# Routed experts in blocks of two 64-row halves instead of blocks of 128 rows

### What is the reference?

```python
# T = 2048 tokens, H = 256, I = 176, E = 64 experts, TOP_K = 8
scores = sigmoid(x @ gate_w.T)
group_scores = sum(top_k((scores + bias).reshape(T, 8, 8), 2))     # 4 of 8 groups are kept
topk_idx = top_k(where(kept, scores + bias, 0), 8)
topk_w = scores[topk_idx] / sum(...) * 2.5
rw = zeros(T, E).at[:, topk_idx].add(topk_w)
expert_out[e] = silu(x @ Wg[e].T) * (x @ Wu[e].T) @ Wd[e].T
routed = einsum('eth,te->th', expert_out, rw)
out = routed + shared(x)
```

### What does the change do?

Lists are rounded up to 64 rows instead of 128. A block is still 128 rows, but its two halves may belong to different experts. At most 320 halves are needed, so 160 blocks run. Each product of a block becomes two: rows 0 to 63 of the block go to output partitions 0 to 63, rows 64 to 127 to partitions 64 to 127, each with its own weights. The second half's weights are first copied into a buffer of their own: gate and up (128 x 704) by VectorE two blocks ahead, down (88 x 512) by ScalarE one block ahead. The routing weight is read in two operations of 64 rows. At the start of a pass of 16 blocks VectorE loads three tables instead of one, ScalarE one instead of none.

```diff
-NBLK = T * TOPK // P + E0
-NRUN = NBLK - 1
+HALVES = 2
+HR = P // HALVES
+NHALF = T * TOPK // HR + E0
+NBLK = NHALF // HALVES
+NRUN = NBLK
+COPY_AHEAD = 2
...
+            wguB = s("wguB", [P, 2, DC, GU])
+            wdnB = s("wdnB", [IC, 2, 2, D])
...
 # ScalarE
+            def second_dn(slot, i, n):
+                act.wait_ge(c_g[n % XS], 16 * (turn(i, n, XS) + 1))
+                act.copy(wdnB[:, n % 2, :, :], wdn[:, bass.ds(slot, 1), :, :].rearrange("p s c n -> p (s c) n")).then_inc(c_dnB, 1)
...                                     # in c_step, behind the eviction of block j-1
+                if inside(j + 1):
+                    second_dn(regs["slot"][n], i, n + 1)
...
+            def load_slots(j):
+                regs["slot"] = table(act, slot_row[:, HALVES - 1, :], j + 1, BLOCKS, NSH, NSH + WSLOT - 1)
...
 # TensorE
+                pe.wait_ge(c_guB, j + 1)
                 for c in range(DC):
-                    last = mm(ps[:, 2 + n % 2, 0:GU], xT[:, n % 2, c, :], wgu[:, bass.ds(slot, 1), c, :], c == 0, c == DC - 1)
+                    mm(ps[FIRST, 2 + n % 2, 0:GU], xT[:, n % 2, c, FIRST], wgu[:, bass.ds(slot, 1), c, :], c == 0, c == DC - 1, skip_group_check=True)
+                    last = mm(ps[SECOND, 2 + n % 2, 0:GU], xT[:, n % 2, c, SECOND], wguB[:, n % 2, c, :], c == 0, c == DC - 1, skip_group_check=True)
...
+                    pe.wait_ge(c_dnB, j)
                     for c in range(2):
-                        last = mm(ps[:, 6 + s2, 0:D], hT[:, s2, c, :], wdn[:, bass.ds(slot, 1), c, :], c == 0, c == 1)
+                        mm(ps[FIRST, 6 + s2, 0:D], hT[:, s2, c, FIRST], wdn[:, bass.ds(slot, 1), c, :], c == 0, c == 1, skip_group_check=True)
+                        last = mm(ps[SECOND, 6 + s2, 0:D], hT[:, s2, c, SECOND], wdnB[:, s2, c, :], c == 0, c == 1, skip_group_check=True)
...
 # VectorE
+            def second_gu(slot, i, n):
+                dve.wait_ge(c_g[n % XS], 16 * (turn(i, n, XS) + 1))
+                dve.tensor_copy(wguB[:, n % 2, :, :], wgu[:, bass.ds(slot, 1), :, :].rearrange("p s c n -> p (s c) n")).then_inc(c_guB, 1)
...
-                dve.tensor_scalar(wS[:, n % XS:n % XS + 1], xg[:, n % XS, bass.ds(D - 1 + regs["expert"][n], 1)], 0.0, None, ALU.add).then_inc(c_w, 1)
+                for q, rows in enumerate((FIRST, SECOND)):
+                    weight = dve.tensor_scalar(wS[rows, n % XS:n % XS + 1], xg[rows, n % XS, bass.ds(D - 1 + regs["expert", q][n], 1)], 0.0, None, ALU.add)
+                    weight.then_inc(c_w, 1)
...                                     # in c_step, behind the product of gate and up
+                if inside(j + COPY_AHEAD):
+                    dve.wait_ge(c_gu, j + 1)
+                    second_gu(regs["slot"][n], i, n + COPY_AHEAD)
...
             def load_experts(j):
-                regs["expert"] = table(dve, exp_row, j, BLOCKS, 1, E0)
+                for q in range(HALVES):
+                    regs["expert", q] = table(dve, exp_row[:, q, :], j, BLOCKS, 1, E0)
+                regs["slot"] = table(dve, slot_row[:, HALVES - 1, :], j + COPY_AHEAD, BLOCKS, NSH, NSH + WSLOT - 1)
```

More of the change, by code:

```diff
@@ L50 @@
 WSLOT = 8
-NBLK = T * TOPK // P + E0
-NRUN = NBLK - 1
+HALVES = 2
[3 more added lines that the diff above has]
+NRUN = NBLK
+HGROUPS = (NHALF + P - 1) // P
+HR_SHIFT = 6
+COPY_AHEAD = 2
 ROWS = T + P
@@ L188, in bass_flamingo @@
             idf = s("idf", [P, NBLK])
-            blkno = s("blkno", [P, 2])
-            le = s("le", [P, 2, E0])
-            eB = s("eB", [P, 2])
+            blkno = s("blkno", [P, HGROUPS])
+            le = s("le", [P, HGROUPS, E0])
+            eB = s("eB", [P, HGROUPS])
             nTL = s("nTL", [P, NLATE, DC, P])
+            wguB = s("wguB", [P, 2, DC, GU])
+            wdnB = s("wdnB", [IC, 2, 2, D])
             size_b = free0 - nc.sbuf_bytes_remaining
@@ L276, in bass_flamingo @@
             idx = s("idx", [P, NBLK], I32)
-            slot_row = s("slot_row", [1, NBLK], I32)
-            exp_row = s("exp_row", [1, NBLK], I32)
+            slot_row = s("slot_row", [1, HALVES, NBLK + COPY_AHEAD], I32)
+            exp_row = s("exp_row", [1, HALVES, NBLK], I32)
             size_c = free1 - nc.sbuf_bytes_remaining
@@ L324, in bass_flamingo @@
         c_dn = sem("c_dn")
+        c_guB, c_dnB = sem("c_guB"), sem("c_dnB")
         l_gu, l_silu, l_h, l_th, l_hT, l_dn, l_x = (
@@ L408, in table @@
             return values
+        FIRST, SECOND = slice(0, HR), slice(HR, P)
         EARLY_B, LATE_B = slice(0, NT - 4), slice(NT - 4, NT)
@@ L709, in _ @@
             own.step(pool.iota(padv[:], [[1, 1]], base=T + 1, channel_multiplier=1, allow_small_or_imprecise_dtypes=True))
-            own.step(pool.iota(blkno[:], [[P, 2]], base=0, channel_multiplier=1, allow_small_or_imprecise_dtypes=True))
+            own.step(pool.iota(blkno[:], [[P, HGROUPS]], base=0, channel_multiplier=1, allow_small_or_imprecise_dtypes=True))
             own.wait()
@@ L754, in gather @@
             def gather(b):
-                need = pool.value_load(exp_row[0:1, b:b + 1], min_val=1, max_val=E0)
+                need = pool.value_load(exp_row[0:1, HALVES - 1, b:b + 1], min_val=1, max_val=E0)
                 pool.wait_ge(w_ready, need)
@@ L759, in gather @@
                     pool.wait_ge(c_tx, b - XS + 1)
-                    pool.wait_ge(c_w, b - XS + 1)
+                    pool.wait_ge(c_w, HALVES * (b - XS + 1))
                 pool.indirect_dma_start(out=xg[:, b % XS, :], out_offset=None, in_=n1_rows,
@@ L1085, in store_y @@
                 act.dma_start(y_rows[bass.ds(b * P, P), :], yC[:, n % YS, :]).then_inc(c_st[n % YS], 16)
+            regs = {}
+            def second_dn(slot, i, n):
+                act.wait_ge(c_g[n % XS], 16 * (turn(i, n, XS) + 1))
+                act.copy(wdnB[:, n % 2, :, :], wdn[:, bass.ds(slot, 1), :, :].rearrange("p s c n -> p (s c) n")).then_inc(c_dnB, 1)
             def c_step(j, i, n):
@@ L1096, in c_step @@
                     act.wait_ge(c_dn, NEARLY + j)
-                    act.wait_ge(c_w, j)
+                    act.wait_ge(c_w, HALVES * j)
                     if not (isinstance(j, int) and j <= YS):
@@ L1109, in _ @@
             s_y_out(NEARLY - 1, (NEARLY - 1) % 2, (NEARLY - 1) // 2)
-            blocks(act, c_step, extra=2)
+            def load_slots(j):
+                regs["slot"] = table(act, slot_row[:, HALVES - 1, :], j + 1, BLOCKS, NSH, NSH + WSLOT - 1)
+            second_dn(act.value_load(slot_row[0:1, HALVES - 1, 0:1], min_val=NSH, max_val=NSH + WSLOT - 1), 0, 0)
+            blocks(act, c_step, extra=2, load=load_slots)
             def l_copy_hT(n):
@@ L1444, in block_rows @@
                 pe.wait_ge(b_eb, 1)
-                for g in range(2):
-                    n = min(P, NBLK - g * P)
+                for g in range(HGROUPS):
+                    n = min(P, NHALF - g * P)
                     last = mm(ps[0:1, 7, P * (g + 1):P * (g + 1) + n], eB[:, g:g + 1], ident[:, 0:n], True, True)
@@ L1480, in load_slot @@
                 if j < NRUN:
-                    slots[j] = pe.value_load(slot_row[0:1, j:j + 1], min_val=NSH, max_val=NSH + WSLOT - 1)
+                    slots[j] = pe.value_load(slot_row[0:1, 0, j:j + 1], min_val=NSH, max_val=NSH + WSLOT - 1)
             def c_transpose(b):
@@ L2110, in _ @@
             dve.wait_ge(b_pos, 1)
-            own.link(dve.tensor_scalar(nbI[:], ps[:, 7, 0:E0], 1.0, float(P - 1), ALU.max, ALU.add))
-            own.link(dve.tensor_scalar(nbI[:], nbI[:], 7, None, ALU.arith_shift_right))
+            own.link(dve.tensor_scalar(nbI[:], ps[:, 7, 0:E0], 1.0, float(HR - 1), ALU.max, ALU.add))
+            own.link(dve.tensor_scalar(nbI[:], nbI[:], HR_SHIFT, None, ALU.arith_shift_right))
             own.link(dve.tensor_copy(nbF[:], nbI[:]))
@@ L2121, in _ @@
             cum = src
-            own.step(dve.tensor_scalar(done_row[:], cum[0:1, PAD:], float(NEARLY), None, ALU.add))
-            for g in range(2):
+            own.link(dve.tensor_scalar(done_row[:], cum[0:1, PAD:], float(HALVES * NEARLY + HALVES - 1), None, ALU.add))
+            own.step(dve.tensor_scalar(done_row[:], done_row[:], 1, None, ALU.arith_shift_right))
+            for g in range(HGROUPS):
                 own.link(dve.tensor_scalar(le[:, g, :], cum[:, PAD:], blkno[:, g:g + 1], None, ALU.is_le))
@@ L2126, in _ @@
             own.link(dve.tensor_tensor(off[:], cum[:, PAD:], nbF[:], ALU.subtract))
-            own.link(dve.tensor_scalar(off[:], off[:], float(P), None, ALU.mult))
+            own.link(dve.tensor_scalar(off[:], off[:], float(HR), None, ALU.mult))
             HT = NT // 2
@@ L2137, in _ @@
             dve.wait_ge(b_pos, 2)
-            blk_slot = slot_row[:]
-            own.link(dve.tensor_scalar(blk_slot, ps[0:1, 7, P:P + NBLK], float(E0 - 1), None, ALU.min))
+            blk_slot = slot_row[:, :, 0:NBLK]
+            own.step(dve.memset(slot_row[:, :, NBLK:], NSH))
```

(7 more changed lines are left out.)

### What did one profiled run look like?

One profiled execution on the slowest core, in us unless ns is written; L12 is line 12 of the kernel. 1 busy time (PEld: TensorE's weight loads), 2 busy tenths in 40 slices (PEclk: granted clock), 3 DMA queues, 4 the chain that ended last, 5 costly groups with the idle time before them and its releaser, 6 DMA issues. The chain is left out here.

```text
span 1419.3 us, 30345 instructions
## 1 busy us (share of the span) xinstructions
PE 1292.7 (91%) x8152; PEld 1038.8 (73%) x8152; DVE 830.8 (59%) x2162; ACT 706.1 (50%) x1862; POOL 520.2 (37%) x580
## 2 busy tenths in 40 slices
PE   4999989999999999999747888889987999999998
PEld 3887667777777777777535666767765889999997
DVE  7979834333333333333348687787777576666666
ACT  2444644444444444444234787877885434444443
POOL 1012343333333333332386667776641111110110
PEclk9999999999999999999967999999998999999999
DMA  4023127677576656733443221221210000000000
GB/s 111 0 91 91 48 60 209 201 221 220 162 207 179 194 161 202 220 117 109 122 130 88 64 70 55 67 64 53 83 53 9 16 16 16 15 15 10 4 8 15
DMA packets 105406, 134.03 MB, mean 94 GB/s; under 512 B 29587, under 2 KB 89331, under 8 KB 105299
## 3 DMA queue, kind: packets, MB, share of 16 engines
q1 hardware_dynamic: 62339, 59.05, 14.1%
q0 software_dynamic: 15456, 48.62, 12.7%
q10 hardware_dynamic: 27504, 25.05, 5.2%
HBM read 100.66 MB, written 32.01 MB: 93 GB/s over the span
## 5 line engine op out<-in xcount | busy, mean ns | idle before, releaser
L761 POOL DMA_INDIRECT xg<-n_rows,idx x191 | 180.6, 946 | 295.1 <-DVE wS L2185 224.9
L1283 PE MATMUL ps<-wgu,xT 128*128 x764 | 258.3, 460 | 0.7 <-ACT xT L1081 0.7
L1283 PE MATMUL ps<-wdn,hT 88*128 (+1 forms) x892 | 227.6, 380 | 4.8 <-ACT hT L1117 2.4
L1161 ACT ACTIVATE pD<-ps,nmx 128x333 f32<-128x333 f32 x256 | 138.9, 546 | 77.9 <-DVE nmx L2344 70.1
L2344 DVE TENSOR_REDUCE nmx<-ps 128x1 f32<-128x333 f32 x256 | 126.4, 498 | 82.3 <-PE ps L1283 81.2
L1283 PEld LDWEIGHTS ps<-wdn,hT 88*128 88x128 f32 x892 | 153.5, 190 | 23.3 <-issue 4.9
L1632 PE MATMUL ps<-ident,pD 128*128 128x128 f32 x768 | 134.1, 285 | 37.0 <-DVE pT L2350 34.9
L2188 DVE TENSOR_TENSOR hC<-sg,ps 128x176 f32<-128x176 f32 x191 | 64.5, 338 | 172.8 <-ACT sg L1091 172.3
L1283 PEld LDWEIGHTS ps<-wgu,xT 128*128 128x128 f32 x764 | 129.8, 190 | 42.1 <-issue 1.2
L2191 DVE COPY hT<-ps 88x256 f32<-88x256 f32 x191 | 80.4, 421 | 130.8 <-PE ps L1379 130.8
L1091 ACT ACTIVATE sg<-ps 128x176 f32<-128x176 f32 x191 | 60.5, 317 | 184.0 <-PE ps L1283 184.0
(11 more groups left out here) (315 smaller groups left out, 2962.4 us busy)
## 6 DMA issues: line engine op xcount, KB each, us to landing
y_rows<-yC ACTq DMA_DIRECT2D x191, 128.0 KB
wgu<-in_wgu SPq DMA_DIRECT2D x64, 352.0 KB
wdn<-in_wdn SPq DMA_DIRECT2D x64, 176.0 KB
xg<-n_rows,idx POOLq DMA_INDIRECT x191, 3.1
kraw<-in_kD SPq DMA_DIRECT2D x8, 308.0 KB, 2.9
x<-in_x SPq DMA_DIRECT2D x4, 512.0 KB, 4.9
n_rows<-nB SPq DMA_DIRECT2D x4, 512.0 KB, 4.4
yg<-y_rows,slotG POOLq DMA_INDIRECT x128, 2.8
```

The lines of the kernel that those rows point to most:

```text
L761: pool.indirect_dma_start(out=xg[:, b % XS, :], out_offset=None, in_=n1_rows, in_offset=bass.IndirectOffsetOnAxis(ap=idx[:, b:b + 1], axis ...
L1161: act.activation(pD[:, k % AHEAD, :], ps[:, score_bank(k), 0:NK1], ACT.Exp, bias=nmx[:, k:k + 1], accum_out=den[:, k // TB // HG1, head_of ...
L1283: return pe.matmul(o, lhsT, rhs, start=start, stop=stop, **kw)
```

### What were the times without the change?

| what | value |
|---|---|
| median of 3 runs | 1422.28 us (1421.66 to 1422.92) |
| the profiled execution's own time | 1421.35 us |
| its span in the trace | 1419.3 us |
| granted TensorE clock, mean | 0.974 |
| TensorE matmul busy, whole span | 1292.7 us (91%) |
| VectorE / ScalarE / GpSimd busy | 830.8 / 706.1 / 520.2 us |
| 200 to 600 us: TensorE / VectorE / ScalarE busy | 392.36 / 134.79 / 166.37 us of 400 |
| 200 to 600 us: granted clock, DMA share | 1.00, 0.66 |
| first and last gather of token rows start | 190.2 us, 665.5 us |
| first and last routing-weight read of a block start | 198.8 us, 684.5 us |

### What was expected?

The prediction took TensorE as the limit in the routed experts and summed 1422 - 77 (fewer blocks) + 83 (changes of shape) + 20 (tables) = 1448 us, range 1405 to 1485, with a 0.74 chance of slower.

### What happened to the run time?

Run time went up by 3.6%.

The changed kernel takes 1475.94 us (median of 9 runs, 1466.33 to 1484.52) against 1423.26 us, a ratio of 1.0358 (95% interval 1.0328 to 1.0389): about 51 us slower by the ratio, 52.7 us between the medians. Its profiled execution took 1478.37 us with a span of 1476.6 us; the mean granted clock fell from 0.974 to 0.954.

The account below looks back on a forecast made before the run.

Parts of the forecast that it names:

- Fewer blocks take away 31 x 2.49 = 77 us: Routed experts on TensorE: running 160 blocks instead of 191, at 2.49 us each, was to save 77 us.
- The halves run side by side: Split products on TensorE: column halves should overlap, streaming as long as now; serial execution, about one chance in twenty, adds 300 us.
- Changes between whole array and halves cost 0.52 us a block, 83 us: TensorE in each block: two groups at an estimated 0.26 us each for changing shape, 83 us over 160 blocks.
- The copies of weights, 704 columns on VectorE and 512 on ScalarE, fit beside the block: VectorE and ScalarE in each block: both weight copies were to fit beside the work of a block.
- The tables add 2.3 us of idling in each of nine passes, 20 us: Starts of passes: two more tables on VectorE were to add some 2.3 us of TensorE idling in each of nine, 20 us.

### Why the prediction had the direction and missed the size

The main cause, outright: the change gives back on TensorE what it saves, and on top of that three table loads of VectorE at the start of every pass of 16 blocks stop the array for 2.3 to 3.0 us and in seven cases of nine bring its clock to half. Without the tables, with fixed values in their place and all else as in the change, the kernel took 1427.56 us, 0.2% over the kernel before; with them it took 1475.94 us. The tables are 48 of the 51 us.

**Fewer blocks take away 31 x 2.49 = 77 us.** Right. With the whole array and no tables, 160 blocks took 2.49 us each, and the kernel ended at 1342.11 us, 82 us under the kernel before; the few us above 77 would fit the 6.3 us of idling that the old kernel's own table had cost TensorE.

**The halves run side by side.** Right: their records start 0.01 us apart, and the up product takes 1.33 us (402.93 to 404.26) where one after the other would take about 2.4 (twice the 1.19 us, 401.81 to 403.00, of the kernel before). The Trainium skill, TensorEngine Tiling (Array Packing), Tiling Modes, states that different tiles can execute in parallel; the trace agrees, with those 0.01 us.

**Changes between whole array and halves cost 0.52 us a block, 83 us.** Right, some 10% short: 3.07 - 2.49 = 0.58 us a block, 93 us in 160 blocks by the rows. By whole runs it is 86 us between the kernels without tables, with halves and with the whole array; half of that, 42 us, came back when the order of TensorE's work was turned so that there are two changes a block instead of four, at the same number of instructions. One change of shape thus costs about 0.145 us (0.58 / 4), spread over both sides of it, and the next weight load does not run ahead of it. The Trainium skill, TensorEngine Tiling (Array Packing), Key Properties, states that changing the tiling mode drains the engine; the trace agrees, with 0.38 us of idle load side before the first whole-array load.

**The copies of weights, 704 columns on VectorE and 512 on ScalarE, fit beside the block.** Right: with them in place and the whole array in use the block took 2.49 us. They took 0.52 and 0.61 us.

**The tables add 2.3 us of idling in each of nine passes, 20 us.** This is the step that failed, in its size. The idling itself was right: TensorE waited 25.4 us at the nine starts of a pass, 2.32 to 3.00 us each, against 6.3 us in nine places before, so 19 us more. The sum left out two things.

The first is what the clock does with such a stall. Around seven of the nine starts the granted clock is at half for some 3 to 10 us, in which a record of the up product takes 0.85 or 0.79 us instead of 0.51 or 0.46. What a start cost in all is told by the distances of VectorE's products of gate and up, one a block, less the usual 3.07 us. Where the clock stayed up, that was 2.4 and 2.5 us, just the idling; where it fell, 4.5 to 7.0 us. In all the nine starts cost 43 us, against 9 us for the old kernel's eleven: 34 us more, of which 19 are idling and the other 15 are mostly the clock. In the trace of before, stalls of at most 0.9 us had left the clock alone, and that was no evidence for 3 us. The Trainium skill, TensorE: Matmul & The Clock Gate, Part 1: The HAM clock gate, describes half rate as the default state that activity releases; this case agrees, with the clock at 1.00 up to the stall and at 0.65 in the window that holds it.

The second is the load of the tables ahead of the first block, which the sum put at nothing. VectorE's first product of gate and up came at 208.80 us, against 201.50 in the kernel before and 201.65 without the tables: 7 us. It is idling and clock together: between 196 and 216 us the mean granted clock was 0.57, against 1.00 before and 0.91 without the tables. What brought the clock down there was not tested.

With these terms the sum comes out for the profiled executions: 1421 - 77 + 93 + 34 + 7 = 1478 us, where 1478.37 us were measured. The term of the tables is 41 us in it, twice the 20 us that it was given. (The 48 us above are the cost against a kernel without any table; the one before had its own.)

Without that term the prediction's sum is 1422 - 77 + 83 = 1428 us, next to the 1427.56 us that the kernel without tables took. That is luck in part: the changes of shape cost some 10 us more than the sum had, and the old kernel's own table, some 9 us, is gone in that kernel too.

ScalarE's own table load looked as long as VectorE's, 4.04 us of waiting for its own issue, and that misled me for a while after the result. Without that table the kernel still took 1472.31 us: at the nine starts TensorE still idled for 26.1 us, and only the first block's product came earlier, by 3 us.

### What carries over to other kernels?

Work out a stall of TensorE as two terms, the idle time and the slow stretch behind it: here seven stalls of 2.85 to 3.00 us cost 5.5 us each on average, nearly twice their idle time, while stalls of 2.32 and 2.48 us, and those of up to 0.9 us in the kernel before, left the clock alone. When a product is split over column halves, group the split products, since the price is paid for each change between whole array and parts and not for each product: two changes a block instead of four were worth 42 us. Load table values in batches, since one load inside a step cost here as much as eight in a batch (0.7 us against 0.09 us a load), and look at how long the batch holds its engine before adding a second table to it.

### What did the runs show of the hardware?

- A batch of 48 register loads from one partition of on-chip memory held VectorE for 4.2 us, but three single loads with computed addresses held it for 2.03 us in a block. Why the batch is so much cheaper for each load was not tested.
- The runs of the changed kernel differ more than those of the kernel before (1466.33 to 1484.52 us against 1421.28 to 1428.52 us), and the mean granted clock goes along: 0.966 in the fastest, 0.948 in the slowest. In the profiled execution the clock fell with the seven stalls of 2.85 to 3.00 us and stayed at 1.00 with those of 2.32 and 2.48 us. Length alone does not decide it: without ScalarE's table, six stalls of 2.94 to 3.27 us brought the clock down, and one of 2.98 us left it at 1.00.
- Column halves stream at the full rate of the whole array: within a group the records of one half follow each other at 0.29 us (400.21, 400.50, 400.80 us in the changed kernel), and 1.19 / 4 = 0.30 us is what the whole array takes for one.
